# x contiguous in SBUF and loaded in 2 KB pieces, the gates' columns in a tile of their own, ScalarE's loads issued ahead of its table

**Profiler page.** How to read it: one execution, slowest core, us unless ns; L and a number is a source line. 1 busy time by engine, 2 the same in 40 slices (tenths; PEclk the granted TensorE clock), 3 DMA queues, 4 the chain that set the end, 5 groups by cost and what they waited for, 6 DMA issues and landing times.

```text
span 51.7 us, 1450 instructions
## 1 busy us (share of the span) xinstructions
PE 44.0 (85%) x457; PEld 41.3 (80%) x457; DVE 33.6 (65%) x176; ACT 22.4 (43%) x81; POOL 31.3 (61%) x71
## 2 busy tenths in 40 slices
PE   0999679999999999898969999999999999995000
PEld 0998557989999999677949998999999999973000
DVE  0005999609658969979998969895692895553000
ACT  3702248797957669900024264163264164500000
POOL 4730488972000897283877777877777777777520
PEclk9999999999999999999999999999999999999999
DMA  0289349999999999920792222668666771111110
GB/s 0 79 264 275 36 75 353 334 326 320 387 387 293 294 311 255 369 84 0 201 263 58 55 55 55 218 150 249 200 188 246 229 269 63 51 47 47 39 48 13
DMA packets 10616, 9.29 MB, mean 180 GB/s; under 512 B 1972, under 2 KB 8127, under 8 KB 10605
## 3 DMA queue, kind: packets, MB, share of 16 engines
q1 hardware_dynamic: 9080, 7.09, 45.7%
q0 software_dynamic: 640, 1.23, 9.0%
q10 hardware_dynamic: 885, 0.84, 4.7%
HBM read 6.29 MB, written 1.22 MB: 145 GB/s over the span
## 4 chain that ended last, share of the span: by engine, by line
PE 40%; DVE 20%; issue 11%; POOL 8%; DMA 7%; ACT 3%; POOLq 2%; DVEq 2%; ACTq 1%
PE bank L1070 11%; PE bank L1096 7%; DMA wq_sb<-in_L_xattn_Wq 7%; POOL out L400 6%; PE bank L939 4%; PE bank L980 4%; DVE top_at L688 2%; PE bank L933 2%; DVE hT L817 2%; POOL rstd L331 2%; POOLq L62 2%; PE bank L986 2%; PE bank L972 2%; PE bank L1058 2%; DVE home_hot L734 2%
## 5 line engine op out<-in xcount | busy, mean ns | idle before, releaser
L400 POOL DMA_INDIRECT out<-y_sb,dst_row x10 | 9.9, 986 | 3.6 <-issue 2.6
L903 PE MATMUL bank<-ones_bf 128*128 128x128 bf16 x136 | 10.9, 236 | 1.2 <-POOL ones_bf L307 1.2
L903 PEld LDWEIGHTS bank<-ones_bf 128*128 128x128 bf16 x136 | 9.9, 107 | 1.3 <-POOL ones_bf L307 1.2
L395 POOL DMA_INDIRECT gat<-token_rows,src_row x9 | 8.8, 973 | 3.3 <-issue 2.1
L331 POOL TENSOR_TENSOR rstd<-varp,half 128x4 f32<-128x4 f32 x4 | 4.2, 1051 | 8.2 <-DVE varp L653 5.2
L523 ACT COPY xsT<-bank 128x128 f32<-128x128 f32 x10 | 2.7, 265 | 13.7 <-PE bank L1058 12.6
L1096 PE MATMUL bank<-w_sb,hT 128*128 128x128 f32 x56 | 7.7, 279 | 0.0
L1070 PE MATMUL bank<-xsT,w_sb 128*128 128x128 f32 x56 | 7.5, 279 | 0.1
L1070 PEld LDWEIGHTS bank<-xsT,w_sb 128*128 128x128 f32 x56 | 6.8, 192 | 0.3 <-ACT xsT L523 0.2
L1096 PEld LDWEIGHTS bank<-w_sb,hT 128*128 128x128 f32 x56 | 6.9, 191 | 0.1
L817 DVE TENSOR_SCALAR hT<-bank,b1T 128x128 f32<-128x128 f32 x14 | 4.3, 346 | 2.7 <-PE bank L1070 2.7
(11 more groups left out here) (168 smaller groups left out, 86.3 us busy)
## 6 DMA issues: line engine op xcount, KB each, us to landing
w_sb<-in_L_ffn_w SPq DMA_DIRECT2D x9, 256.0 KB, 6.1
w_more<-w_sb SPq DMA_DIRECT2D x6, 256.0 KB, 3.0
w_sb<-in_L_ffn_w SPq DMA_DIRECT2D x1, 1024.0 KB, 8.8
w_sb<-in_L_ffn_w SPq DMA_DIRECT2D x1, 768.0 KB, 4.9
token_rows<-rows ACTq DMA_DIRECT2D x2, 276.0 KB, 5.1
x_sb<-in_x SPq DMA_DIRECT2D x2, 256.0 KB, 3.7
b_wide<-in_L_ffn_b SPq DMA_DIRECT2D x1, 512.0 KB, 8.2
b_more<-b_wide SPq DMA_DIRECT2D x3, 64.0 KB
```

What stands on the lines that cost most here:

```text
L395: pool.indirect_dma_start(gat[:, j, :], None, rows_dram, bass.IndirectOffsetOnAxis(src_row[:, j:j + 1], 0)).then_inc(gathered[j], 16)
L400: pool.indirect_dma_start(out_dram, bass.IndirectOffsetOnAxis(dst_row[:, j:j + 1], 0), y_sb[:, j, :], None, bounds_check=N - 1, oob_is_err ...
L903: pe.matmul(to[:, 0:P], ones_bf[:, :], ones_bf[:, :], start=True, stop=True)
```

**Timings so far.**

| | before |
|---|---|
| median of three runs | 53.83 us (53.46 to 53.85) |
| the profiled execution's own time | 53.43 us |
| its span in the profile | 51.7 us |
| PE busy | 44.0 us (85%) |
| DVE busy | 33.6 us (65%) |
| ACT busy | 22.4 us (43%) |
| POOL busy | 31.3 us (61%) |
| granted TensorE clock, mean | 0.999 |
| DMA packets; under 2 KB | 10616; 8127 |

**Task.**

```python
x = x + cross_attention(layernorm(x), ctx)   # x [2, 512, 128] f32, ctx [2, 77, 128]; one head of 128
x = x + moe(layernorm(x))

def moe(x):                                  # E = 8 experts, top 2 of a softmax over logits x @ gate_w + gate_b
    out = 0
    for i in range(8):
        wi = dispatch[:, i:i + 1]            # 0, or the softmax weight of a chosen expert
        h = relu((x * wi) @ w1[i] + b1[i])   # 128 -> 512
        y = h @ w2[i] + b2[i]                # 512 -> 128
        out = where(wi > 0, y, out)          # the later of the two chosen experts stands
    return out
```

**Change tried.** x has a tile of its own without the gate columns between its rows, so both sides of its load are 2 KB contiguous in each partition. The gate columns have the tile `xg`. x is added to PSUM by products of 256 columns, ahead of the wait for the gate columns, and those by products of 16 columns. ScalarE issues its four loads ahead of the activation that brings its table. Two counts of `keep_warm` products are lower by three.

```diff
-        x_sb = sb("x_sb", [P, B, I, EXT])
+        x_sb, xg = sb("x_sb", [P, B, I, D]), sb("xg", [P, B, I, E])
...
-        WARM_START, WARM_CTX, WARM_WQ, WARM_ROUTER, WARM_PART, WARM_RANK, WARM_HOME, WARM_TURN = 28, 9, 5, 40, 3, 17, 8, 5
+        WARM_START, WARM_CTX, WARM_WQ, WARM_ROUTER, WARM_PART, WARM_RANK, WARM_HOME, WARM_TURN = 25, 6, 5, 40, 3, 17, 8, 5
...
-            sp.dma_start(x_sb[:, 0, :, 0:D], x_dram[0]).then_inc(x_loaded[0], 16)
-            sp.dma_start(x_sb[:, 1, :, 0:D], x_dram[1]).then_inc(x_loaded[1], 16)
+            sp.dma_start(x_sb[:, 0], x_dram[0]).then_inc(x_loaded[0], 16)
+            sp.dma_start(x_sb[:, 1], x_dram[1]).then_inc(x_loaded[1], 16)
...
-            act.wait_ge(warm_ready, 1)
-            act.activation(warm[:, :], warm[:, :], ACT.Exp)
             act.dma_start(ctx_sb[:, :, :], ctx_in.rearrange("b s d -> s b d")).then_inc(ctx_loaded, 16)
             act.dma_start(wk_sb[:, :], Wk).then_inc(wk_loaded, 16)
             act.dma_start(wq_sb[:, :], Wq).then_inc(wq_loaded, 16)
             act.dma_start(wv_sb[:, :], Wv).then_inc(wv_loaded, 16)
+            act.wait_ge(warm_ready, 1)
+            act.activation(warm[:, :], warm[:, :], ACT.Exp)
...
-                dve.tensor_tensor(x_sb[:, b, :, D:], s_bank[b][:, 0:I * (SKV + E)].rearrange(
+                dve.tensor_tensor(xg[:, b], s_bank[b][:, 0:I * (SKV + E)].rearrange(
                     "p (i s) -> p i s", i=I)[:, :, SKV:], over_e(std[:, b * I:(b + 1) * I]), ALU.mult).then_inc(xg_ready, 1)
...
             def add_x(b):
-
+                for h in range(I // 2):
+                    pe.matmul(bank[4 + 2 * b + h][:, 0:2 * EXT].rearrange("p (i d) -> p i d", i=2)[:, :, 0:D], ident[:, :],
+                              x_sb[:, b, 2 * h:2 * h + 2, :], start=True, stop=False, skip_group_check=True)
+
+            def add_gates(b):
                 pe.wait_ge(xg_ready, b + 1)
-                for i in range(I):
-                    pe.matmul(x1_tile(b, i), ident[:, :], x_sb[:, b, i, :], start=i % 2 == 0, stop=False,
-                              skip_group_check=True)
+                for h in range(I // 2):
+                    pe.matmul(bank[4 + 2 * b + h][:, 0:2 * EXT].rearrange("p (i d) -> p i d", i=2)[:, :, D:], ident[:, :],
+                              xg[:, b, 2 * h:2 * h + 2, :], start=False, stop=False, skip_group_check=True)
...
             add_x(0)
+            add_gates(0)
             transpose_p(0)
             add_x(1)
+            add_gates(1)
```

More of the change, by code:

```diff
@@ L591, in normalize @@
             def normalize(t):
-                dve.tensor_scalar(xn[:, t // I, t % I], x_sb[:, t // I, t % I, 0:D], mv[:, t, 0:1], rstd[:, t:t + 1],
+                dve.tensor_scalar(xn[:, t // I, t % I], x_sb[:, t // I, t % I], mv[:, t, 0:1], rstd[:, t:t + 1],
                                   ALU.subtract, ALU.mult).then_inc(xn_ready, 1)
@@ L597, in _ @@
                 dve.wait_ge(x_loaded[b], 16)
-                variance(lambda i: x_sb[:, b, i, 0:D], b, stats, mv, varp)
+                variance(lambda i: x_sb[:, b, i], b, stats, mv, varp)
             dve.wait_ge(rstd_ready, 1)
```

**Outcome.** The kernel now needs 0.73% more time.

| | before | after |
|---|---|---|
| median | 53.40 us (53.23 to 53.88, 21 runs) | 53.81 us (53.67 to 54.15, 21 runs) |
| ratio after to before | | 1.0073, 95% interval 1.0053 to 1.0093 |
| span of the profiled execution | 51.7 us | 52.0 us |
| DMA packets | 10616 | 9848 |

The kernel became 0.7% slower, 0.39 us by the ratio (0.0073 x 53.40). More runs of the kernel before moved its own median from 53.83 to 53.40 us.

What follows compares the result with a forecast made beforehand. The prediction took the start to be bound by waiting for inputs, with x the limit. From 53.83 us, 0.5 us gained and 0.14 us added gave 53.47, set at 53.4 us for Wq's wait; range 52.8 to 54.0 us.

Steps and rivals of the forecast that it cites:

- a change within 1%: Whole kernel: time within 1% of before, chance 0.47, against 0.42 for faster and 0.11 for slower by over 1%.
- What bounds the start: Ahead of the softmax: the kernel waits for its inputs, not for an engine, and x stays the limit.
- The path of Wq: Start, Wq through two products and two evictions to the scores: expected at least 0.5 us earlier, so x stays the limit.
- The gain of x's pieces: Load of x at the start: wider pieces, a quarter of the descriptors, bring the first half an estimated 0.5 us sooner.
- a bound of 0.8 us: Load of x: 3.7 us for one half against 2.9 us for 16 KB; the difference caps the wider pieces' gain.
- ScalarE's order: Start, path of Wq: ScalarE's issues no longer wait for the word to start its warming activation, worth 0.1 to 0.2 us.
- the strongest case against the forecast: Start: the table load ends late, delays first eviction, keys and scores; gain eaten, 0.14 us loss stays, 54.1 us.
- Fewer warming products do no harm: TensorE before the data: fewer warming products only shorten a stretch there; the granted clock was expected to stay.
- The price of the new products: TensorE, scores to attention sums, no gaps: split products take 2.19 us against 2.05 us, 0.14 us more.
- Eight of 16 columns: TensorE, new gate products: eight passes at 0.055 us, the rate of the narrow products, 0.44 us.
- The old products were priced: TensorE, products of before: sixteen passes of 136 columns take 1.12 + 0.93 = 2.05 us.
- The sum: Whole kernel: 53.83 - 0.5 + 0.14 = 53.47 us, taken as 53.4 us as the wait for Wq may give more.

**Why the prediction was wrong.**

The main cause of the measured outcome: the products that bring x and its gate columns into PSUM were split in two kinds, and on a TensorE that works without a gap this costs 0.73 us, while x's wider pieces save only 0.39 us between the two traces. With the split products alone, in a kernel otherwise as before, the time rose to 54.23 us, ratio 1.014 (1.0072 to 1.0208), and TensorE's stretch from the first product of x to the last attention product grew from 3.87 to 4.60 us; with the old products put back into the changed kernel, which took a second load of x, the stretch was 3.88 us and the ratio 0.9973 (0.9933 to 1.0012).

The measured 53.81 us lie inside the range of 52.8 to 54.0 us, and a change within 1% had the largest chance, 0.47. Neither speaks for the reasoning: a gain of 0.43 us was forecast from 53.83 us and a loss of 0.39 us came, and the forecast of 53.4 us is near because more runs set the kernel before itself at 53.40 us. That is luck.

**What bounds the start: right.** The prediction said that the start waits for inputs and that x sets it. The statistics moved from 4.40 to 4.01 us and the scores from 8.54 to 8.15 us, by the same 0.39 us. In all eight kernels that were traced the scores start 1.54 to 1.56 us behind the first normalisation of x, and 1.33 to 1.52 us behind the product that waits for Wq. The path of Wq was expected at least 0.5 us sooner, so that x would stay the limit; that product came only 0.28 us sooner (7.06 to 6.78 us), and x set the start all the same.

**The gain of x's pieces, 0.5 us: the right size, 0.39 us in this pair of traces.** It was an estimate below a bound of 0.8 us, the difference between the landing time of x and that of a small load. The five traced kernels with pieces of 2 KB reach the products of x at 11.38 to 11.63 us, the three with 512 B at 12.02 to 12.12 us; the means are 0.54 us apart. What the prediction did not say is where the gain lies. SyncE's instruction for one half lasts 0.40 instead of 0.68 us, and the first packet starts at 1.98 instead of 2.34 us; the time from it to the statistics is 2.03 and 2.06 us. By the Trainium skill, "DMA: Bandwidth & Descriptors", section Specifications, 512 B is the smallest transfer that reaches line rate. The traces agree as far as they go: pieces four times wider shortened the issue and not, to speak of, the transfer.

**ScalarE's order, 0.1 to 0.2 us on its own path: true there, worth nothing in the end.** Its first load was issued at 0.78 instead of 0.94 us. Putting ScalarE's loads first in the kernel before changed nothing (ratio 0.9992, 0.9963 to 1.0020), as x and not Wq held the scores. In the same way the strongest case against the forecast, a late table load that delays the first eviction, did not come about: the eviction started at 4.45 instead of 4.34 us, released by TensorE, and with the table put back in front the changed kernel kept its ratio, 1.0062 (1.0008 to 1.0116).

**Fewer warming products do no harm: right.** With the old counts put back the changed kernel kept its ratio, 1.0077 (1.0040 to 1.0113).

**The price of the new products, 0.14 us: the step that failed.** It was 0.73 us in the trace. Two errors lie in it.

- "Eight of 16 columns, at the 0.055 us of a pass of the narrow products, 0.44 us." A pass of 16 columns costs 0.11 us: with twice as many narrow passes over the same columns, a group of eight took 0.79 us where one of four took 0.35 us. Eight cost 0.88 us, not 0.44. The row from which the price came, four passes of 8 columns in 0.22 us (line 964), misled in two ways. Its weights are 128x77, and its passes start 0.070 us apart; the new products have weights of 128x128, the identity, and start 0.112 us apart. And the first step of such a group is only 0.03 us in either case, so the group looks shorter than what it costs: behind it the first two passes of the next group lie further apart. In after the four narrow passes show as 0.35 us, and the groups behind them show 0.49 and 0.56 us where before they show 0.44 and 0.47 us. The trace of before held a better row: a product of 8 columns with weights of 128x128 (line 924), whose two weight loads start 0.11 us apart.
- The old products were priced with the 0.19 us by which the first group is longer than the second (1.12 against 0.93 us), the new ones without it, though the new first group has it too (1.06 against 0.87 us). Like for like the forecast would have been 0.33 us, not 0.14.

Put right: before, 16 passes at 0.93 / 8 = 0.116 us are 1.86 us; after, 8 passes at 0.87 / 4 = 0.218 us are 1.74 us, and 8 at 0.11 us are 0.88 us. That is 0.76 us more, against 0.73 us in the trace.

The price of a short pass is that of the weights that it loads. With 8 moving columns in both, passes start 0.070 us apart with weights of 77 columns and 0.112 us apart with 128; with 128 columns of weights, 8 and 16 moving columns cost the same. This compares two groups of products; no run changed the width of the weights alone. By the Trainium skill, "TensorE: Matmul & The Clock Gate", section LDWEIGHTS, a weight load lasts, in ns, its number of columns divided by 1.2, whatever the rows; for 128 columns that is an estimate of 0.107 us. The spacing of 0.11 us agrees; the record of one such load, from its start to its end, is longer, 0.19 us. In this reading the old form was the balanced one: 136 columns took 0.116 us and hid the load of the next weights almost wholly. The products of 16 columns laid it bare eight times, and those of 256 columns, at 0.218 us, cost as much per column as the old ones (both 0.85 ns), so that they gave back only 0.12 us.

**The sum.** Forecast: 0.5 us gained and 0.14 us lost. Shown: 0.39 us gained and 0.73 us lost, 0.34 us slower at the end of the stretch, and the same shift reaches the expert layers (27.07 to 27.40 us). The measured ratio gives 0.39 us.

**The prospect of a gain is not settled.** The changed kernel with the old products was 0.47 us ahead in its trace, but that was the fastest of its runs (52.94 us); its ratio shows 0.3% with an interval up to 1.0012. Whether its second load of x costs something in the others was not tried apart.

**What to carry to other kernels.**

When a product is split into a wide and a narrow one, count passes, not columns: each pass has a floor, here 0.11 us with 128x128 fp32 weights and 0.07 us with 128x77, and a few columns that ride along with a wide operand are nearly free. Price a new instruction from a row with the same weight shape, price both sides of a difference from the same kind of group, and take the cost of short passes from the stretch between two fixed points, not from their own group. And a layout that makes a load better has to be paid by all its readers: here the load gained 0.39 us and the reader on the busiest engine gave back 0.73 us.

**What the runs showed of the hardware that was not expected.**

- Products of 16 columns and of 8 columns with weights of 128x128 cost the same 0.11 us per pass, as much as a transpose of 128 columns with such weights (four of x's in 0.44 us). With weights of 128x77 passes of 8 columns start 0.07 us apart.
- Issuing a load of 256 KB from SyncE took 0.68 and 0.60 us with pieces of 512 B, and 0.40 and 0.41 us with pieces of 2 KB; its first packet moved from 2.34 to 1.98 us, and the loads behind it started sooner too: bq's issue moved from 2.83 to 2.17 us. From the first packet on, the two sizes took the same time within the spread of the traces (2.06 and 2.03 us).
- The moment at which the warming products double their pace, from 0.107 to 0.056 us apart, did not follow their number. In the four traces with 28 and 9 of them it came at 3.8, 3.9, 5.0 and 6.0 us, in the four with 25 and 6 at 3.9, 4.4, 5.3 and 6.3 us. In each trace the record of a granted clock of 1.00 (2.4 GHz) begins at that moment. The profile prints 1.00 for the time ahead of it as well, where the products ran at half that pace. The late change cost nothing that could be measured, as TensorE was not what held the start.
